# A graph layer on one core: attribute parts made while edges are placed, queries as three bf16 parts, one key matmul for four tiles, additions spread over the step

### Which function is being tuned?

```python
qkv = layernorm(x) @ Wqkv + bqkv             # x: 3125 x 256; 16 heads, 8 wide for q and k, 16 for v
qe = q[src] * 8**-0.5 + edge_attr @ Wq_rpe + bq_rpe    # 50000 edges, edge_attr: 50000 x 18
ke = k[dst] + edge_attr @ Wk_rpe + bk_rpe
compat = einsum('ehd,ehd->eh', qe, ke)
attn = segment_softmax(compat, src)
x = x + segment_sum(v[dst] * attn[..., None], src)
x = x + ffn(layernorm(x))                    # on the 1561 nodes that a router score ranks highest
```

### What was edited?

The three bf16 parts of each attribute are made in `place_edges` and stored in the record, which grows from 22 to 60 words; `attend` reads them in place, and the ACT and POOL instructions that made them there are gone. Each query block is split into three bf16 parts when it is made; the one-hots are transposed as bf16, and a tile's queries take three bf16 matmuls instead of one f32 matmul. The four f32 key matmuls of a step (128 columns each) become one of 512 columns. The additions 1 to 3 of a step move to later places in VectorE's order. Cut to its core:

```diff
-ONE, SRC, LOW, DST, WIDE = ATTRS, ATTRS + 1, ATTRS + 2, ATTRS + 3, ATTRS + 4
+SRC, LOW, DST, WIDE = KS // 2, KS // 2 + 1, KS // 2 + 2, KS // 2 + 3
...
@@ place_edges, ACT: step
-                act.activation(record[:, u, :, 0:ATTRS], attr_sb[...], ACT.Copy)
+                act.activation(record_parts[:, u, :, 0:3, 0:ATTRS], group.unsqueeze(2).broadcast_to([EP, HALF, 3, ATTRS]), ACT.Copy).then_inc(part_made, 1)
...
+                act.wait_ge(rest_made, n * 2 + 1)
+                act.activation(record_parts[:, u, :, 3:5, 0:ATTRS], attr_rest[:, 0].unsqueeze(2).broadcast_to([EP, HALF, 2, ATTRS]), ACT.Copy).then_inc(part_made, 1)
                 if more(n):
                     copy_low_rows(n + 1, 1 - u)
+                act.wait_ge(rest_made, n * 2 + 2)
+                act.activation(record_parts[:, u, :, 5, 0:ATTRS], attr_rest[:, 1], ACT.Copy).then_inc(records_built, 1)
@@ place_edges, DVE: add_bias
+                nc.vector.scalar_tensor_tensor(q_whole[:], W0[0:BN, 0:QK], -SCALE, bq_scaled[:], ALU.mult, ALU.add).then_inc(q_split, 1)
...
+                nc.vector.tensor_copy(q[:, 0], q_whole[:]).then_inc(q_split, 1)
+                nc.vector.tensor_tensor(q_rest[:], q_whole[:], q[:, 0], ALU.subtract).then_inc(q_split, 1)
+                nc.vector.tensor_copy(q[:, 1], q_rest[:]).then_inc(q_split, 1)
+                nc.vector.tensor_tensor(q[:, 2], q_rest[:], q[:, 1], ALU.subtract).then_inc(q_split, 1)
@@ place_edges, DVE: step
                     one_hots(n + 1, 1 - u)
+                dve.wait_ge(part_made, n * 2 + 1)
+                nc.vector.tensor_tensor(attr_rest[:, 0], attr_sb[...], record_parts[:, u, :, 0, 0:ATTRS], ALU.subtract).then_inc(rest_made, 1)
...
                 last.then_inc(ranks_ready, 1)
+                dve.wait_ge(part_made, n * 2 + 2)
+                nc.vector.tensor_tensor(attr_rest[:, 1], attr_rest[:, 0], record_parts[:, u, :, 3, 0:ATTRS], ALU.subtract).then_inc(rest_made, 1)
@@ attend, DVE: step
                 add_sums(0)
                 if b == 1 and maxima:
                     full_maxima(m)
-                add_sums(1)
                 if exists(B):
                     nc.vector.tensor_tensor(product[:], keys[:, bb % 2], P_q[:], ALU.mult).then_inc(product_ready, 1)
-                add_sums(2)
+                add_sums(1)
                 if b == 0 and maxima:
                     scan_forward(m)
-                add_sums(3)
                 if exists(B):
                     nc.vector.tensor_reduce(score[...], product[...], AX.X, ALU.add).then_inc(score_ready, 1)
                 if b == 0 and maxima:
                     scan_backward(m)
                     part_values(m)
+                add_sums(2)
                 if b == 1 and maxima:
                     factors(m)
                 if exists(V):
                     nc.vector.tensor_tensor(weighted[...], kv[...], weights[...], ALU.mult).then_inc(weighted_ready, 1)
+                add_sums(3)
                 if b == 0 and maxima:
                     carries(m)
@@ attend, PE: step
                     for k in range(BATCH):
-                        nc.tensor.matmul(P_k[:, cols], attr_rows[:, bb % 2, cols], wstack[:, 1, :], start=True, stop=False)
-                        last = nc.tensor.matmul(P_k[:, cols], ident[:], kv[:, pg, bb * BATCH + k, 0:QK], start=False, stop=True)
-                    last.then_inc(k_ready, 1)
+                        nc.tensor.matmul(P_k[:, cols], attr_rows[:, bb % 2, cols], wstack[:, 1, :], start=k == 0, stop=False, skip_group_check=True)
+                    nc.tensor.matmul(P_k[:].rearrange("p (t d) -> p t d", d=QK), ident[:], kv[:, pg, bb * BATCH:(bb + 1) * BATCH, 0:QK],
+                                     start=False, stop=True, skip_group_check=True).then_inc(k_ready, 1)
...
-                        last = nc.tensor.transpose(P_rows[0:BN, k * 128:(k + 1) * 128], onehot[:, pg, bb * BATCH + k], ident[:])
+                        last = nc.tensor.transpose(P_nodes[:, k * 128:(k + 1) * 128], onehot[:, pg, bb * BATCH + k].bitcast(BF16)[:, 1::2], ident_b[:])
...
-                        last = nc.tensor.matmul(P_q[:, cols], node_rows[:, bb % 2, cols], q, start=False, stop=True)
+                        for j in range(3):
+                            last = nc.tensor.matmul(P_q[:, cols], node_rows[:, bb % 2, cols], q[:, j], start=False, stop=j == 2)
```

More of the change, by code:

```diff
@@ L46 @@
 RING = 3
-ONE, SRC, LOW, DST, WIDE = ATTRS, ATTRS + 1, ATTRS + 2, ATTRS + 3, ATTRS + 4
+ATTR_PARTS, WEIGHT_PARTS = (0, 0, 0, 1, 1, 2), (0, 1, 2, 0, 1, 0)
+PAIRS = len(ATTR_PARTS)
+AK = ATTRS + 1
+KS = PAIRS * AK
+SRC, LOW, DST, WIDE = KS // 2, KS // 2 + 1, KS // 2 + 2, KS // 2 + 3
 VD = HEAD_V + 1
@@ L67, in gnn_ffn_kernel @@
         c = {
-            "q": lasting("q_sb", [BN, NB, QK]),
+            "q": lasting("q_sb", [BN, NB, 3, QK], BF16),
             "bucket_of_tile": lasting("bucket_of_tile", [1, NT], I32),
@@ L311, in place_edges @@
         record = sb("record", [EP, 2, HALF, WIDE])
+        record_parts = record[:].rearrange("p u k w -> p (u k w)").bitcast(BF16).rearrange("p (u k w) -> p u k w", u=2, k=HALF)[:, :, :, 0:KS].rearrange("p u k (j a) -> p u k j a", a=AK)
+        attr_rest = sb("attr_rest_of_group", [EP, 2, HALF, ATTRS])
+        q_whole = sb("q_whole", [BN, QK])
+        q_rest = sb("q_rest", [BN, QK])
         stats = sb("stats", [BN, 6])
@@ L344, in place_edges @@
         ones_set = sem("ones_set")
+        part_made = sem("part_made")
+        rest_made = sem("rest_made")
+        q_split = sem("q_split")
         records_free = sem("records_free")
@@ L379, in _ @@
         def _(pool):
-            nc.gpsimd.memset(record[:, :, :, ONE], 1.0).then_inc(ones_set, 1)
+            nc.gpsimd.memset(record_parts[:, :, :, 0:3, ATTRS].rearrange("p u k j -> p (u k) j"), 1.0).then_inc(ones_set, 1)
+            nc.gpsimd.memset(record_parts[:, :, :, 3:6, ATTRS].rearrange("p u k j -> p (u k) j"), 0.0).then_inc(ones_set, 1)
             def step(n, u, node=None):
@@ L397, in _ @@
             act.sem_inc(low_rows_ready, 1)
-            act.wait_ge(ones_set, 1)
+            act.wait_ge(ones_set, 2)
             def copy_low_rows(n, u):
@@ L408, in step @@
                 act.wait_ge(records_free, n + 1)
-                act.activation(record[:, u, :, 0:ATTRS], attr_sb[:, bass.ds(n * (HALF * ATTRS), HALF * ATTRS)].rearrange("p (k a) -> p k a", a=ATTRS), ACT.Copy)
+                group = attr_sb[:, bass.ds(n * (HALF * ATTRS), HALF * ATTRS)].rearrange("p (k a) -> p k a", a=ATTRS)
+                act.activation(record_parts[:, u, :, 0:3, 0:ATTRS], group.unsqueeze(2).broadcast_to([EP, HALF, 3, ATTRS]), ACT.Copy).then_inc(part_made, 1)
                 act.activation(record[:, u, :, SRC], src_f[:, columns(n)], ACT.Copy)
                 act.activation(record[:, u, :, LOW], low_b[:, columns(n)], ACT.Copy)
-                act.activation(record[:, u, :, DST].bitcast(I32), dst_i[:, columns(n)], ACT.Copy).then_inc(records_built, 1)
+                act.activation(record[:, u, :, DST].bitcast(I32), dst_i[:, columns(n)], ACT.Copy)
+                act.wait_ge(rest_made, n * 2 + 1)
+                act.activation(record_parts[:, u, :, 3:5, 0:ATTRS], attr_rest[:, 0].unsqueeze(2).broadcast_to([EP, HALF, 2, ATTRS]), ACT.Copy).then_inc(part_made, 1)
                 if more(n):
                     copy_low_rows(n + 1, 1 - u)
+                act.wait_ge(rest_made, n * 2 + 2)
+                act.activation(record_parts[:, u, :, 5, 0:ATTRS], attr_rest[:, 1], ACT.Copy).then_inc(records_built, 1)
                 if node is not None:
@@ L435, in add_bias @@
                 dve.wait_ge(qkv_ready, i + 1)
-                nc.vector.scalar_tensor_tensor(c["q"][:, bass.ds(i, 1), :].rearrange("p a d -> p (a d)"), W0[0:BN, 0:QK], -SCALE,
-                                               bq_scaled[:], ALU.mult, ALU.add)
+                q = c["q"][:, bass.ds(i, 1)].rearrange("p a j d -> p (a j) d")
+                nc.vector.scalar_tensor_tensor(q_whole[:], W0[0:BN, 0:QK], -SCALE, bq_scaled[:], ALU.mult, ALU.add).then_inc(q_split, 1)
                 dve.wait_ge(kv_out_free, i + 1)
                 nc.vector.tensor_tensor(kv_out[:], W0[0:BN, QK:QKV], bqkv_sb[:, QK:QKV], ALU.add).then_inc(kv_ready, 1)
+                dve.wait_ge(q_split, i * 5 + 1)
+                nc.vector.tensor_copy(q[:, 0], q_whole[:]).then_inc(q_split, 1)
+                dve.wait_ge(q_split, i * 5 + 2)
+                nc.vector.tensor_tensor(q_rest[:], q_whole[:], q[:, 0], ALU.subtract).then_inc(q_split, 1)
+                dve.wait_ge(q_split, i * 5 + 3)
+                nc.vector.tensor_copy(q[:, 1], q_rest[:]).then_inc(q_split, 1)
+                dve.wait_ge(q_split, i * 5 + 4)
+                nc.vector.tensor_tensor(q[:, 2], q_rest[:], q[:, 1], ALU.subtract).then_inc(q_split, 1)
             def one_hots(n, u):
@@ L459, in step @@
                     one_hots(n + 1, 1 - u)
+                dve.wait_ge(part_made, n * 2 + 1)
```

(36 more changed lines are left out.)

### What does the profiler show before the change?

The page is one execution under the profiler, slowest core; times in us unless marked ns, Lnnn a source line. Parts: engine busy times, 40 slices in busy tenths (PEclk is TensorE's granted clock), DMA queues, the critical chain, the costliest instruction groups (busy, mean ns, idle before and its releaser), DMA issues. The chain is left out here.

```text
span 1513.9 us, 30829 instructions
## 1 busy us (share of the span) xinstructions
PE 1258.6 (83%) x8255; PEld 1041.8 (69%) x8256; DVE 1071.0 (71%) x2890; ACT 643.1 (42%) x1632; POOL 866.1 (57%) x883
## 2 busy tenths in 40 slices
PE   5777787888787870799898989898989997489998
PEld 4665675776665650688787878787878785267776
DVE  8664555555555452468888888888888888797993
ACT  0111111111111111777776767677777773233332
POOL 0177777777777775667777767677767771000000
PEclk9966556555666555989999999999999999699999
DMA  9100000000000002445454545454545452401002
GB/s 310 27 19 19 19 14 19 19 19 19 19 14 19 19 20 61 131 115 141 126 137 127 141 120 141 118 137 125 143 119 141 126 128 35 147 0 44 0 0 85
DMA packets 112812, 119.76 MB, mean 79 GB/s; under 512 B 69270, under 2 KB 89830, under 8 KB 112486
## 3 DMA queue, kind: packets, MB, share of 16 engines
q0 software_dynamic: 39168, 86.26, 21.8%
q1 hardware_dynamic: 69838, 28.71, 7.9%
q10 hardware_dynamic: 3736, 4.06, 0.8%
HBM read 101.68 MB, written 17.23 MB: 79 GB/s over the span
## 5 line engine op out<-in xcount | busy, mean ns | idle before, releaser
L765 POOL DMA_INDIRECT kv<-kv_rows,rec x416 | 435.5, 1047 | 125.4 <-issue 121.9
L387 POOL DMA_INDIRECT edge_records<-record,slot x392 | 386.7, 986 | 136.9 <-issue 123.4
L995 DVE TENSOR_TENSOR acc<-acc,ps_z 128x272 f32 x416 | 179.3, 431 | 73.8 <-issue 28.7
L1062 PE MATMUL ps_z<-weighted,onehot 128*128 128x272 f32 x832 | 225.3, 405 | 4.7 <-DVE acc L995 4.7
L537 PEld LDWEIGHTS ps_a<-running,low_rows 128*128 128x128 f32 x784 | 154.8, 297 | 36.9 <-issue 36.6
L1062 PEld LDWEIGHTS ps_z<-weighted,onehot 128*128 128x128 f32 x832 | 145.0, 192 | 43.3 <-DVE acc L995 18.9
L409 ACT ACTIVATE record<-attr_sb 128x144 f32 (+1 forms) x49 | 15.8, 323 | 360.0 <-SPq L369 360.0
L537 PE MATMUL ps_a<-running,low_rows 128*128 128x25 f32 x784 | 152.2, 354 | 10.2 <-issue 9.1
L1138 PE MATMUL ps_q<-q_sb,node_rows 128*128 x832 | 154.2, 306 | 0.0
L1104 PE MATMUL ps_k<-kv,ident 128*128 128x128 f32 x832 | 152.9, 305 | 0.0
L1138 PEld LDWEIGHTS ps_q<-q_sb,node_rows 128*128 128x128 f32 x832 | 128.0, 194 | 12.3
(11 more groups left out here) (217 smaller groups left out, 2382.6 us busy)
## 6 DMA issues: line engine op xcount, KB each, us to landing
kv<-kv_rows,rec POOLq DMA_INDIRECT x416, 3.1
edge_records<-record,slot POOLq DMA_INDIRECT x392, 2.1
kv_rows<-kv_out SPq DMA_DIRECT2D x25, 192.0 KB, 1.9
edge_records<-empty SPq DMA_DIRECT2D x16, 286.0 KB, 10.9
rec<-edge_records SPq DMA_DIRECT2D x26, 176.0 KB, 3.8
x_sb<-in_x_dram ACTq DMA_DIRECT2D x1, 3072.0 KB
attr_sb<-in_edge_attr_dram SPq DMA_DIRECT2D x1, 2646.0 KB
x_again<-in_x_dram SPq DMA_DIRECT2D x4, 640.0 KB, 4.4
```

The lines of the kernel that those rows point to most:

```text
L387: nc.gpsimd.indirect_dma_start(out=records, out_offset=bass.IndirectOffsetOnAxis(ap=slot[:, u, k:k + 1], axis=0), in_=record[:, u, k, :], ...
L765: nc.gpsimd.indirect_dma_start(out=kv[:, u, t, :], out_offset=None, in_=kv_rows, in_offset=bass.IndirectOffsetOnAxis(ap=rec[:, u, t, DST:D ...
L995: nc.vector.tensor_tensor(a, a, P_z[k][0:BN, 0:ACCW], ALU.add).then_inc(added, 1)
L1062: nc.tensor.matmul(P_z[k][0:BN, 0:ACCW], onehot[:, pz, bz * BATCH + k], weighted[:, bz % 2, k].rearrange("p h d -> p (h d)"), start=True, ...
```

### What were the times without the change?

| what | value |
|---|---|
| time, median of 3 | 1518.69 us |
| profiled execution: its own time / its span | 1515.62 / 1513.9 us |
| granted TensorE clock, 200 to 480 us (placing) | 0.55 to 0.61 |
| granted TensorE clock, 700 to 1100 us (attending) | 1.00 |
| 700 to 1100 us: PE busy / DVE busy | 374 / 335 us |
| 700 to 1100 us: POOL busy / ACT busy | 291 / 289 us |
| ps_k from f32 rows, 128x128, mean of one (L1104) | 301 ns |
| ps_q from f32 rows, mean of one (L1138) | 303 ns |
| product (L1008) / score reduction (L1018), mean of one | 679 / 678 ns |
| first load of a step's queries / start of the product that waits for them, b = 3 to 0 | 913.97 / 915.82 us |
| starts of two successive tiles' query loads (L1137) | 909.25, 909.58 us |
| weight loads of four one-hot transposes (L1111), duration of the group | 0.47 us |
| starts of product in one chunk, b = 1, 2, 3, 0, 1 | 900.95, 905.43, 911.04, 915.82, 925.93 us |

### Faster or slower?

New time over old: 1.0941, so slower.

The changed kernel takes 1659.76 us (median of 4 runs, 1657.82 to 1667.41) against 1517.86 us before: ratio 1.0941, 95% interval 1.0901 to 1.098. It is slower by 142 us; the forecast was 1573 us in a range of 1500 to 1620.

What follows compares the result with a forecast made beforehand. The prediction took a cycle between VectorE and TensorE, decided by their order, to bound the attending loop: +52 us there, +6 us for placing, clearing about offset by savings, giving 1573 us, 8 times in 10 between 1500 and 1620.

Steps and rivals of the forecast that it cites:

- the size of that chain: Attending loop: last addition, fourth sum, queries, next product make steps of 5.6 us; some 2.1 us a chunk, 25 chunks, +52 us.
- The tail from the end of the fourth addition to the next product: Attending loop, TensorE's fourth sum and queries: 0.6 + 1.5 = 2.1 us with shorter queries, only one addition (0.43) filling it.
- the gathering of part ends: Attending loop, from b = 0: it stands behind the same fourth sum, about 0.6 us more.
- The forecast's own steps: Attending loop: 5.6 us a step, against 4.5 (b 1 to 2), 5.6 and 4.8 before.
- TensorE's savings: Attending loop, shorter queries and one-hot transposes (0.47 to 0.35 us), keys little: about 0.5 us a step.
- a query tile of 0.28 us: Attending loop, TensorE: a tile of queries goes from 0.335 to some 0.28 us with bf16 weight loads.
- Placing, forecast at +6 us: Placing loop: splits and rests on VectorE and its earlier wait for the free record, 0 to +1 us per two groups.
- the start, at 0 to 10 us: Kernel start: larger records to clear cost 0 to 10 us; making parts at the attending loop's start saves about as much.
- The other side, 1470 us: Attending loop: TensorE's savings and spread waits shorten a chunk by up to 2 us, queries' tail hidden; faster 0.22.

### Why the prediction had the direction and missed the size

**The main cause.** The change is slower because of the new places of VectorE's additions: with these places alone put into the kernel before, it took 1656.0 us against 1515.67 (+140.3), and with the old places put back into the changed kernel 1517.06 us (ratio 1.0009 to before). The rest of the change costs and saves about the same. The additions free the banks of TensorE's sums; TensorE makes the queries of the next step only after its fourth sum; VectorE's next product needs these queries. Once the fourth addition came last on VectorE, the two engines took turns: product to the end of the fourth addition 3.46 us, from there to the next product 2.56 us, 6.0 us a step. Before, the last addition came soon after the product, and the queries ran beside the reduction and weighted. The Trainium skill, "PSUM — Partial Sum Buffer", section "Engine vs sequencer instructions", says that VectorE's queue is strict FIFO and that matmuls start in program order; the trace agrees: with the fourth addition still to come, the weights of the fourth sum came 1.01 us late, and the queries behind it waited too.

**Who bounds the attending loop.** The forecast said that VectorE and TensorE are both near their limit, that VectorE's idle time was mostly its own, and that the order therefore decides. That held. So did the chain that it named: fourth addition, fourth sum, queries, product. The product's wait for the queries went from 7.1 us in 550 us of the loop to 105.8 us in 700.

**The step that failed: the size of that chain.** It was put at 2.1 us for each chunk of four steps (b = 0 to 3), +52 us in all. It measured 4.9 us a chunk (25.0 to 29.9, medians) and +119.8 us from first to last product. Three terms were too small:

- The tail from the end of the fourth addition to the next product was put at 0.6 + 1.5 = 2.1 us, the 1.5 because the queries were to get shorter. It measured 0.63 + 1.93 = 2.56 us. From the queries' first load to the product it had been 1.85 us with f32 queries, and three bf16 matmuls a tile did not shorten it. That is 0.46 us more than forecast in each of three steps.
- At b = 0, where VectorE also carries the softmax's extremes, one more wait was counted, 0.6 us for the gathering of part ends. There are two. In the timeline of the changed kernel, in two successive chunks:

```profile
903.96 0.17 DVE L958 TENSOR_TENSOR carry_parts<-part_of,ps_max 128x16 f32<-128x16 f32 x1 [0.52 <-PE ps_max L1096]
...
930.15 0.43 DVE L997 TENSOR_TENSOR acc<-acc,ps_z 128x272 f32 x1
...
931.64 0.22 DVE L948 TENSOR_TENSOR_SCAN chain_f<-chain_pen,chain_f,ps_max 16x8 f32<-16x8 f32 x1 [1.05 <-PE ps_max L1128]
...
933.78 0.50 PEld L1096 LDWEIGHTS ps_max<-carry_heads,heads_wide 16*128 16x128 f32 x2
...
934.42 0.17 DVE L958 TENSOR_TENSOR carry_parts<-part_of,ps_max 128x16 f32<-128x16 f32 x1 [1.04 <-PE ps_max L1096]
```

  The scan of the ends waits 1.05 us. Then the carried values go back to TensorE, whose matmul for them stands behind the four tiles of queries, and the next operation of VectorE waits 0.52 us more in the first chunk, at a granted clock of 1.00, and 1.04 us in the second, where the clock was 0.50 from 932 to 938 us. The median from b = 0 to b = 1 went from 10.11 to 11.57 us, +1.5.
- The sum itself was added up short. The forecast's own steps, 5.6 against 4.5, 5.6 against 5.6 and 5.6 against 4.8, and 0.6, make 2.5 us and not 2.1. With three times 0.46 and 0.9 more at b = 0 this gives 4.8 of the measured 4.9 us.

The total of 1573 us is not the sum of its terms either: 1518.7 + 52 + 6 make 1577, with nothing left over from the start.

**A term that the forecast did not have: TensorE's clock.** Before, the granted clock was 1.00 in every step from the third chunk on. In the changed kernel 19 of these 95 steps have a stretch at 0.50, and against the median of the other steps of the same b they are together some 15 us longer, by estimate. With the new places alone in the kernel before it is 25 steps and some 41 us; with the old places in the changed kernel it is 6 steps, which are no longer than the others. So +140.3 and +141.9 us are alike partly by chance: the places alone cost 137.6 us between first and last product, more of it at the lower clock, and the whole change 119.8 us there and 17.0 + 8.2 us ahead of the loop. Where the clock fell in the changed kernel, TensorE had just been busy for only 1.09 of 2.00 us and had otherwise waited for additions. That such waits bring the lower clock is not shown by a run of its own. What is shown is that the 25 steps came with the new places, since nothing else differed between the two kernels.

**TensorE's savings, "about 0.5 us a step", and a query tile of 0.28 us.** The forecast had both. Its own parts, four tiles at 0.055 us and 0.12 us for the transposes, make 0.34 and not 0.5. A tile took 0.38 to 0.41 us instead of 0.335 where the queries follow a wait, as they do in the changed kernel. With the old order put back it took 0.23 us at b = 2. The work is the same four matmuls in both, so the saving was there where the queries were issued without a wait ahead of them, and not in the loop that the change made. The kernel with the old order shows what all of TensorE's, ScalarE's and GpSimd's relief in the loop is worth: 21.4 us over the whole loop, 0.7 us a chunk by the medians, 0.2 us a step.

**Placing, forecast at +6 us, and the start, at 0 to 10 us.** Placing measured +8.2 us, from scatters that take 1008 ns instead of 986 on average, 8.6 us over 392 of them, and not from VectorE. The start cost 17.0 us: clearing 12.5 MB of records instead of 4.6 (16 transfers of 780 and of 286 KB) outlasts the counting of the edges by 17.7 us of idle time. The forecast had the transfer but not that the first stage ends with it. Against these two, with the old order put back, stand 21.4 us gained in the loop and 2.4 us at its start, which is why the change without its order comes out at 1.0009.

**The other side, 1470 us.** It was the case in which the time from the fourth addition over the queries to the next product stays hidden and a chunk gets up to 2 us shorter. With the fourth addition behind weighted it can't be hidden: VectorE has one addition, 0.43 us, to put against 2.56. With the old order it is hidden, and the loop gains 0.7 us a chunk. Whether spread additions that leave it hidden would gain the rest, no run shows.

### What carries over to other kernels?

Before an operation is moved within one engine's order, follow what it releases on the other engines and what stands behind that in their orders, until it comes back: here a spread that took the additions' waits for one another from 23.5 to 7.8 us made 106 us of waits for the queries. A loop between two engines is priced by adding its pieces from one trace, at their durations after the wait has ended, and by each place where it is crossed; a saving on one of its engines only counts if it lies in the loop. Changes that are bundled want to be run apart: one part of this one cost 140 us, and the rest came out at nothing, some 25 us ahead of the loop against as much saved in and around it. And when waits between engines are added, look at TensorE's granted clock in the new trace: here it took some 15 us, and some 41 us in the kernel with the new places alone.

### What did the runs show of the hardware that was not expected?

The same four bf16 matmuls took 0.17 us longer right after a wait than when TensorE still had work ahead of them. They are one tile of queries; three of them have a register in the address, and each of the three has a register operation of 46 ns on TensorE's sequencer in the trace. The starts of successive tiles' weight loads in the changed kernel, right after a wait:

```profile
923.27 0.10 PEld L1139 LDWEIGHTS ps_q<-wstack,attr_rows 114*128 114x128 bf16 x1
...
923.41 0.34 PEld L1141 LDWEIGHTS ps_q<-q_sb,node_rows 128*128 128x128 bf16 x3
...
923.67 0.10 PEld L1139 LDWEIGHTS ps_q<-wstack,attr_rows 114*128 114x128 bf16 x1
```

and with the old order, at b = 2, where the sums were still running when the queries were issued:

```profile
920.04 0.10 PEld L1139 LDWEIGHTS ps_q<-wstack,attr_rows 114*128 114x128 bf16 x1
...
920.10 0.21 PEld L1141 LDWEIGHTS ps_q<-q_sb,node_rows 128*128 128x128 bf16 x3
...
920.27 0.10 PEld L1139 LDWEIGHTS ps_q<-wstack,attr_rows 114*128 114x128 bf16 x1
```

Tile to tile it is 0.40 us in the first and 0.23 us in the second; the granted clock was 1.00 in both stretches of 3 us. So three bf16 matmuls in place of one f32 matmul lost time right after a wait: from the first load to the product it took 1.99 us (median from b = 1 and 2) in the changed kernel and 1.84 us in the kernel before with the new order. The difference of the tiles, 0.17 us, is near to three times 46 ns. That the register operations make it fits, and is not shown: no run took them away.

TensorE's granted clock fell to 0.50 for some six us in the changed kernel, and for some ten us in the kernel before with the new order, though TensorE had work again from the moment it fell. Ahead of both falls it had stood still in two waits for additions. At 0.50 two f32 weight loads lasted 0.55 us together instead of 0.30, and four bf16 ones 0.54 to 0.64 instead of 0.35.
